# Edge ranking of a two-layer graph network: block totals, carries and final positions made on TensorE, the second ordering first, and 16 of its scatters issued before the first row gathers

## The chip, the cores and the metric

The kernel runs on one core of one Trainium2 chip. The metric is the device time of one execution in microseconds (us), the median of several runs. Times inside an execution are counted from the first instruction of its profile.

## The reference, cut to what matters

A graph with 3125 nodes of 256 features and 50000 edges passes through two graph layers, each followed by a feed-forward layer with experts. Both graph layers gather rows by one end of each edge and add them up by the other end:

```python
edge_index = jnp.stack([src, dst])          # dst arrives sorted, src doesn't
x = x + _L0_gnn_ref(_layernorm(x), ..., edge_index, edge_weight)
x = x + _L0_ffn_ref(_layernorm(x)[None], ...)[0]
x = x + _L1_gnn_ref(_layernorm(x), edge_index, ...)
x = x + _L1_ffn_ref(_layernorm(x)[None], ...)[0]
# layer 0: msg = logmap(x[src], x[dst]) * edge_weight;  agg = segment_sum(msg, dst)
# layer 1: alpha from x_h[row], x_h[col] with row, col = src, dst; out = segment_sum(messages, row)
```

So layer 0 sums by `dst` and layer 1 by `src`.

## The kernel before

**Layout.** Nodes lie in 25 blocks (NB) of 125 (BN). Edges lie as 125 partitions by 400 columns (EP, EC). For each of the two orderings (`which` 0 by `dst`, 1 by `src`) the kernel finds the position of every edge in a list sorted by block of 125 nodes. Edge payloads are then put in that order into DRAM (`buckets`), and later stages read the list in items of 256 or 512 edges that belong to one block.

**Ordering, before the change.** On VectorE (DVE) `bucket(which)` compares all keys with the 26 block bounds in one large instruction (line 1200), takes differences to get 25 0/1 planes `hot` (1202), and goes through the 25 blocks. For each, TensorE (`ranks`, lines 607 and 608) gives a column total and a count of the earlier partitions, and DVE does a scan with a running end (1211), a copy (1212), an add (1213), a product with the plane (1216) and an add into `pos_f` (1217). Each waits for the one before. Then the item tables follow from comparisons of 224 or 124 item numbers with 25 block ends on all partitions (1242 to 1256). All of `bucket(0)` and then all of `bucket(1)` stand ahead of the layer norm in DVE's program.

**What follows on DVE.** `norm_stats` (1269 and on), the normalised rows (1287), a square on ScalarE (968), a reduction (1298), which signals `table0_ready`. ScalarE then writes `table0` to DRAM (970). DVE meanwhile splits norms (1300 to 1305), prepares the bias (1309 to 1317), makes the first of three bf16 parts of the rows (1566), waits for the table to be written and makes the other two (1568 to 1572).

**The other queues.** SyncE (SP) loads inputs, waits for the positions and for `order_known` (whether `dst` was unsorted). As it is sorted here, the payload of ordering 0 goes to DRAM in one transfer (450) and the scatter of ordering 0 is skipped on both queues. Then SP reads the items' first edges into registers and loads edge items (`item_loads0`, 406). Once these are all issued it stages the scatter of ordering 1 (376, 378). GpSimd (POOL) builds constants, waits for `order_known`, then issues 448 row gathers from `table0` (537), 400 scatters of ordering 1 (521) and 496 row gathers from `table1` (560), each an indirect DMA. While POOL scatters, TensorE, ScalarE and DVE do the end of layer 0 and the first feed-forward layer, and write `table1`.

Of the kernel before, what the change touches and what calls it, by code (L numbers as in the profile page):

```python
# [10 lines left out]
I32 = mybir.dt.int32  # L11


D = 256
NB = 25
# [25 lines left out]
SUM_BANKS = 3  # L41
SC = 8
# [20 lines left out]
START = {"rank_free": 3, "hot_n0_ready": 1, "nd_read": 1, "sum_read0": SUM_BANKS, "hot_n_ready": 1, "ad_copied": 1,  # L63
# [62 lines left out]
def gnn_moe_kernel(nc, x, src, dst, edge_weight, g0_w, g0_b, sW1, sb1, sW2, sb2, sW3, sb3, eW1, eb1, eW2, eb2,  # L126
# [7 lines left out]
    with ctx:  # L134
# [35 lines left out]
        bounds = sb("bounds", [128, NB + 1])  # L170
# [10 lines left out]
        ends = sb("ends", [128, NB + 1])  # L181
        blk = [sb(f"blk{i}", [128, NB + 1]) for i in range(5)]
        pool_mark = sb("pool_mark", [1, 2])
        marks = sb("marks", [128, 20])
        blk_i = [sb(f"blk_i{i}", [128, NB], I32) for i in range(2)]
# [4 lines left out]
        stage_pos = [sb(f"stage_pos{i}", [EP, SC], I32) for i in range(2)]  # L190
        stage_pay = [sb(f"stage_pay{i}", [EP, SC * 4]) for i in range(2)]
# [22 lines left out]
        pos_f, pos_v, incl = cut(EC, EP), cut(EC, EP), cut(EC)  # L214
        item_ge = cut(NIMAX * NB).rearrange("p (i h) -> p i h", h=NB)
        ge = rows[0:EP, :, :].rearrange("p b f -> p (b f)")[:, 0:(NB + 1) * EC // 2].bitcast(BF16)
        ge = ge.rearrange("p (h t) -> p h t", t=EC)
        hot = acc[0:EP, 0:NB * EC // 2].bitcast(BF16)
        hot3 = hot.rearrange("p (h t) -> p h t", t=EC)
# [16 lines left out]
        late = sb("late", [128, 2 * 2500])  # L236
        hot_w = late[:, 0:T0 * BN].rearrange("p (j n) -> p j n", n=BN)
# [49 lines left out]
        def cut_late(*shape):  # L287
# [8 lines left out]
            if len(shape) == 3:  # L296
# [22 lines left out]
                 "dve_step keys_ready hot_ready rank_mm rank_free pos_ready items_ready staged_0 staged_1 "  # L319
# [21 lines left out]
        def _(sp):  # L341
# [28 lines left out]
            def scatter_staging(which):  # L370
# [4 lines left out]
                def step(it, par):  # L375
                    sp.dma_start(stage_pos[par][:, :], pos[which][:, bass.ds((2 * it + par) * SC, SC)])\
                      .then_inc(S[f"{staged}{par}"], 16)
                    sp.dma_start(stage_pay[par][:, 0:SC * wid],
                                 flat[:, bass.ds((2 * it + par) * (SC * wid), SC * wid)])\
                      .then_inc(S[f"{staged}{par}"], 16)  # L380

                for par in range(2):
                    step(0, par)
# [62 lines left out]
            sp.wait_ge(S["pos_ready"], 1)  # L446
            sp.wait_ge(S["order_known"], 1)
# [9 lines left out]
            sp.wait_ge(S["pos_ready"], 2)  # L457
# [15 lines left out]
        def _(pool):  # L473
# [9 lines left out]
            pool.iota(bounds[:, :], [[BN, NB + 1]], base=0, channel_multiplier=0, allow_small_or_imprecise_dtypes=True)  # L483
# [23 lines left out]

            def take_wait():

                pool.nop(nofuse=True)  # L510

            def scatter(which):

                wid = (4, 2)[which]
                staged, scattered = (("staged_", "scattered_"), ("staged1_", "scattered1_"))[which]
                with pool.Fori(0, NSC // 2) as it:
                    for par in range(2):
                        pool.wait_ge(S[f"{staged}{par}"], it * 32 + 32)
                        take_wait()
                        for c in range(SC):  # L520
                            pool.indirect_dma_start(  # L521
                                out=buckets[which], out_offset=bass.IndirectOffsetOnAxis(ap=stage_pos[par][:, c:c + 1], axis=0),
                                in_=stage_pay[par][:, c * wid:(c + 1) * wid], in_offset=None)\
                                .then_inc(S[f"{scattered}{par}"], 16)
# [47 lines left out]

            pool.wait_ge(S["order_known"], 1)
# [9 lines left out]
        def _(pe):  # L583
# [13 lines left out]

            def ranks(which):

                pe.wait_ge(S["hot_ready"], which + 1)  # L600
                with pe.Fori(0, NB // CH) as i:
                    for c in range(CH):
                        a, b = bank[2 * (c % 4)], bank[2 * (c % 4) + 1]

                        pe.wait_ge(S["rank_free"], i * CH + c + which * NB + (3 if c == 0 else 0))
                        r = hot[:, bass.ds((i * CH + c) * EC, EC)]
                        pe.matmul(a[:, 0:EC], ones_b[:, :], r, start=True, stop=True)
                        pe.matmul(b[0:EP, 0:EC], before[:, :], r, start=True, stop=True).then_inc(S["rank_mm"], 1)
# [271 lines left out]

            ranks(0)
            pe.wait_ge(S["misplaced_ready"], 1)
            pe.matmul(bank[0][:, 0:1], ones_b[:, :], misplaced_b[:, :], start=True, stop=True).then_inc(S["misplaced_mm"], 1)
            ranks(1)
# [247 lines left out]
        def _(dve):  # L1132
# [64 lines left out]
            do(dve.memset(ends[:, 0:1], 0.0))  # L1197

            def bucket(which):
                do(tt(ge, key[which].unsqueeze(1).to_broadcast([EP, NB + 1, EC]),  # L1200
                      bounds[0:EP, :].unsqueeze(2).to_broadcast([EP, NB + 1, EC]), ALU.is_ge))
                tt(hot3, ge[:, 0:NB, :], ge[:, 1:NB + 1, :], ALU.subtract).then_inc(S["hot_ready"], 1)
                do(dve.memset(pos_f, 0.0))
                with dve.Fori(0, NB // CH) as i:
                    own.enter(i, 4 * CH)
                    for c in range(CH):
                        a, b = bank[2 * (c % 4)], bank[2 * (c % 4) + 1]
                        h = i * CH + c
                        dve.wait_ge(S["rank_mm"], h + (which * NB + 1))

                        do(dve.tensor_tensor_scan(incl, a[:, 0:EC], ones_row[:, :], ends[:, bass.ds(h, 1)], ALU.add, ALU.mult))
                        do(dve.tensor_copy(ends[:, bass.ds(h + 1, 1)], incl[:, EC - 1:EC]))
                        ins = tt(pos_v, incl[0:EP, :], b[0:EP, 0:EC], ALU.add)
                        ins.then_inc(S["rank_free"], 1)
                        dve.wait_ge(S["rank_free"], h + (which * NB + 4))
                        do(tt(pos_v, pos_v, hot[:, bass.ds(h * EC, EC)], ALU.mult))
                        do(tt(pos_f, pos_f, pos_v, ALU.add))
                own.leave(NB // CH, 4 * CH)
                dve.tensor_copy(pos[which][:, :], pos_f).then_inc(S["pos_ready"], 1)
                if which == 0:  # L1220
                    do(dve.tensor_copy(next_f[:, :], next_i[:, :]))
                    tt(pos_v[:, 0:EC - 1], key[0][:, 0:EC - 1], key[0][:, 1:EC], ALU.is_gt)
                    do(tt(pos_v[:, EC - 1:EC], key[0][:, EC - 1:EC], next_f[:, :], ALU.is_gt))
                    do(dve.tensor_reduce(misplaced[:, :], pos_v, AX.X, ALU.max))
                    dve.tensor_copy(misplaced_b[:, :], misplaced[:, :]).then_inc(S["misplaced_ready"], 1)
                    dve.wait_ge(S["misplaced_mm"], 1)
                    dve.tensor_copy(misplaced_i[:, :], bank[0][:, 0:1]).then_inc(S["order_known"], 1)
                    dve.wait_ge(S["order_known"], 1)

                cnt, have, past, base, step = (v[:, :] for v in blk[0:5])  # L1230
                do(tt(cnt[:, 0:NB], ends[:, 1:], ends[:, 0:NB], ALU.subtract))
                G, NI = GS[which], NIS[which]
                nos, starts, ge_i = item_no[:, 0:NI], item_f[:, 0:NI], item_ge[:, 0:NI, :]
                do(ts(blk_i[0][:, :], cnt[:, 0:NB], float(G - 1), None, ALU.add))
                do(ts(blk_i[1][:, :], blk_i[0][:, :], LOG_GS[which], None, ALU.arith_shift_right))
                do(dve.tensor_copy(have[:, 0:NB], blk_i[1][:, :]))
                do(dve.memset(past[:, 0:1], 0.0))
                do(dve.tensor_tensor_scan(past[:, 1:], have[:, 0:NB], ones_row[:, 0:NB], 0.0, ALU.add, ALU.mult))
                do(stt(base, past, -float(G), ends[:, :], ALU.mult, ALU.add))
                do(dve.memset(step[:, NB - 1:NB], 0.0))  # L1240
                do(tt(step[:, 0:NB - 1], base[:, 1:NB], base[:, 0:NB - 1], ALU.subtract))
                do(tt(ge_i, nos.unsqueeze(2).to_broadcast([128, NI, NB]),
                      past[:, 1:].unsqueeze(1).to_broadcast([128, NI, NB]), ALU.is_ge))
                total(item_base[which][:, :], ge_i)
# [11 lines left out]
                ts(item_base[which][:, :], item_base[which][:, :], float(BN), None, ALU.mult).then_inc(S["items_ready"], 1)  # L1256
                dve.wait_ge(S["items_ready"], which + 1)

            bucket(0)
            bucket(1)  # L1260


# [699 lines left out]
```

## Time and profile before

| | us |
|---|---|
| median of 3 runs | 3282.23 (3281.31 to 3292.15) |
| the profiled execution's own time | 3287.54 |
| its span, first to last instruction | 3285.8 |
| busy in it: TensorE, DVE, ScalarE, POOL | 2240.5, 1944.1, 1229.7, 1450.6 |

An instruction's row gives its start, its duration, engine, line, what it writes and reads, and in brackets how long the engine had been idle and what ended that. The granted clock of TensorE is 1.00 at 2.4 GHz and 0.50 at 1.2 GHz.

### The profile page before, as it was taken

How to read it: one execution, taken by the hardware profiler on the slowest of the kernel's cores; microseconds unless marked ns; L12 is line 12 of the kernel's file. 1: busy time of each engine (PE TensorE's matmuls, PEld its weight loads, DVE VectorE, ACT ScalarE, POOL GpSimd, SP SyncE). 2: the span in 40 equal slices, each digit the busy share in tenths (PEclk: the TensorE clock that was granted, in tenths of full speed). 3: DMA queues.
4: the chain of work that ended last, by engine and by line, in shares of the span. 5: the costliest groups of instructions: out<-in, count | busy, mean ns of one | idle time of the engine just before them, and what ended most of it. 6: DMA issues, size and time to landing. Idle time of an engine off the chain costs nothing. (4 is left out here: it accounts for less than half of the span.)

```text
span 3285.8 us, 47942 instructions
## 1 busy us (share of the span) xinstructions
PE 2240.5 (68%) x11103; PEld 1537.5 (47%) x11104; DVE 1944.1 (59%) x6891; ACT 1229.7 (37%) x3341; POOL 1450.6 (44%) x1370
## 2 busy tenths in 40 slices
PE   1010288878862405896468888888888784999996
PEld 0000166556541303563345565666655553666664
DVE  6888466666658595224357777777776667222221
ACT  0000366666631121111146666666665552211220
POOL 1000677777768888777544444444444330000000
PEclk8555589899976756777667778787777766999998
DMA  2000244443471000000122222222223553000001
GB/s 55 10 0 15 79 104 104 101 103 99 104 66 25 2 2 3 3 2 3 39 68 62 61 65 66 65 68 66 59 66 61 53 53 65 1 0 0 0 0 39
DMA packets 147814, 151.07 MB, mean 46 GB/s; under 512 B 97655, under 2 KB 117383, under 8 KB 147716
## 3 DMA queue, kind: packets, MB, share of 16 engines
q0 software_dynamic: 58112, 126.92, 19.0%
q1 hardware_dynamic: 80230, 14.78, 2.4%
q10 hardware_dynamic: 9374, 8.39, 0.9%
q14 instruction: 76, 0.62, 0.1%
q8 instruction: 22, 0.36, 0.0%
HBM read 138.01 MB, written 10.92 MB: 45 GB/s over the span
## 5 line engine op out<-in xcount | busy, mean ns | idle before, releaser
L560 POOL DMA_INDIRECT work<-table_gnn,work x496 | 469.7, 947 | 636.6 <-PE bank L636 443.5
L537 POOL DMA_INDIRECT work<-table_gnn,pay x448 | 441.7, 986 | 513.1 <-DMA table_gnn<-rows 338.9
L521 POOL DMA_INDIRECT edges_by_src<-stage_pay,stage_pos x400 | 528.3, 1321 | 121.8 <-issue 112.4
L636 PE MATMUL bank<-work 128*125 128x260 f32 x992 | 382.3, 538 | 2.4 <-DVE work L1520 1.7
L1527 DVE TENSOR_REDUCE work<-bank 125x4 f32<-125x512 f32 x496 | 326.2, 688 | 91.7 <-PE bank L729 86.0
L671 PE MATMUL bank<-work,late 128*125 128x257 f32 x896 | 268.9, 430 | 50.2 <-DVE rows L1360 30.1
L636 PEld LDWEIGHTS bank<-work 128*125 128x125 f32 x992 | 244.1, 264 | 65.0 <-DVE work L1520 2.1
L729 PE MATMUL bank<-work,sel_head 12*125 12x128 bf16 x1984 | 253.8, 266 | 2.4 <-ACT work L938 1.1
L729 PEld LDWEIGHTS bank<-work,sel_head 12*125 12x125 bf16 x1984 | 184.6, 165 | 149.6 <-issue 123.9
L716 PE MATMUL bank<-pay,ident_b 125*125 125x512 bf16 x496 | 239.8, 504 | 20.9 <-ACT pay L1015 20.4
L1042 ACT ACTIVATE work<-work 128x65 f32<-128x65 f32 x992 | 243.4, 333 | 0.0
L938 ACT ACTIVATE work<-bank 125x512 bf16<-125x512 f32 (+2 forms) x226 | 137.1, 666 | 257.2 <-PE bank L761 197.5
L1352 DVE CUSTOM_DVE_ANT_0 bank<-work,bank 128x256 f32<-128x256 f32 x448 | 191.5, 430 | 69.0 <-DMA work<-table_gnn,pay 57.9
L761 PE MATMUL bank<-ident,work 125*128 125x125 f32 x200 | 32.7, 323 | 285.3 <-issue 121.7
L660 PE MATMUL bank<-acc_all,tmp_all 125*128 x896 | 174.8, 290 | 74.1 <-DVE pay L1352 72.9
L1062 ACT ACTIVATE work<-bank,b_s 128x375 f32<-128x375 f32 (+1 forms) x160 | 83.4, 521 | 358.4 <-PE bank L861 358.4
L671 PEld LDWEIGHTS bank<-work,late 128*125 128x125 f32 x896 | 171.0, 211 | 91.3 <-issue 44.3
L861 PE MATMUL bank<-work,acc_all 128*128 128x375 f32 (+1 forms) x640 | 212.4, 454 | 0.0
L876 PE MATMUL bank<-tmp_all,work 128*125 128x256 f32 x800 | 178.8, 382 | 6.5 <-DVE work L1919 6.5
L1919 DVE TENSOR_TENSOR work<-work,bank 128x375 f32<-128x375 f32 (+1 forms) x160 | 76.9, 481 | 155.7 <-ACT work L1062 153.7
L761 PEld LDWEIGHTS bank<-ident,work 125*128 125x128 f32 x200 | 27.2, 167 | 291.1 <-issue 122.1
L876 PEld LDWEIGHTS bank<-tmp_all,work 128*125 128x125 f32 x800 | 148.1, 188 | 32.7 <-DVE work L1919 7.9
(430 smaller groups left out, 4047.4 us busy)
## 6 DMA issues: line engine op xcount, KB each, us to landing
work<-table_gnn,work POOLq DMA_INDIRECT x496, 2.8
work<-table_gnn,pay POOLq DMA_INDIRECT x448
edges_by_src<-stage_pay,stage_pos POOLq DMA_INDIRECT x400, 2.6
pay<-edges_by_dst SPq DMA_DIRECT2D x224, 4.0 KB
table_gnn<-rows ACTq DMA_DIRECT2D x1, 3222.7 KB
table_gnn<-rows ACTq DMA_DIRECT2D x1, 3137.2 KB
x_rows<-in_x_dram SPq DMA_DIRECT2D x1, 3125.0 KB
out_dram<-x_rows SPq DMA_DIRECT2D x1, 3125.0 KB
```

What stands on the lines that cost most here:

```text
L521: pool.indirect_dma_start(out=buckets[which], out_offset=bass.IndirectOffsetOnAxis(ap=stage_pos[par][:, c:c + 1], axis=0), in_=stage_pay[p ...
L537: pool.indirect_dma_start(out=far0[slot][:, j, 0:S0], out_offset=None, in_=table0, in_offset=bass.IndirectOffsetOnAxis(ap=ebuf0[slot].bitc ...
L560: pool.indirect_dma_start(out=far1[slot][:, j, 0:S1], out_offset=None, in_=table1, in_offset=bass.IndirectOffsetOnAxis(ap=ebuf[slot].bitca ...
L636: mm = pe.matmul(bank[6 + k][0:BN, 0:SA], hot_e[slot][:, j, :], far1[slot][:, j, 0:SA], start=(jj == 0), stop=(jj == SUB - 1))
L671: mm = pe.matmul(bank[5 + (u * IPH0 + k) % SUM_BANKS][0:BN, 0:S0], hot_w[:, j, :], far0[slot][:, j, 0:S0], start=(jj == 0), stop=(jj == SU ...
L716: pe.matmul(bank[TOP_BANKS[j % 4]][0:BN, :].rearrange("p (h e) -> p h e", h=H), ident_b[0:BN, 0:BN], pen[par][:, j * 128:(j + 1) * 128].un ...
L729: mm = pe.matmul(bank[TOP_BANKS[j % 4]][0:BN, h * 128:(h + 1) * 128], sel_head[:, h, :], adT[:, j * 128:(j + 1) * 128], start=False, stop= ...
L861: mm = pe.matmul(t[:, 0:n], W1_s[:, k, m * 128:(m + 1) * 128], xT[:, k, c0:c0 + n], start=(k == 0), stop=(k == 1))
L876: pe.matmul(t[0:BN, 0:D], hid_sel[:, m, b * BN:(b + 1) * BN], W2_s[:, m, :], start=(m == 0), stop=False)
L1042: last = act.activation(part, part, ACT.Copy, scale=ad[3][:, j, h:h + 1])
L1352: dve.tensor_tensor_reduce(out=near, in0=far0[slot][:, j, 0:D], in1=near, scale=1.0, scalar=0.0, op0=ALU.mult, op1=ALU.add, accum_out=gram ...
L1527: dve.tensor_reduce(tile_max[slot][:, j, :], bank[TOP_BANKS[j % 4]][0:BN, :].rearrange("p (h e) -> p h e", h=H), AX.X, ALU.max).then_inc(S ...
```

## The change

- A block number is now worked out for each edge (`block_hots`: five instructions), and each plane is one comparison with a constant. The planes of both orderings exist at once (the second in the tile `late`).
- TensorE sums each block's plane into one row of a bank (`block_totals`: 25 matmuls into 57 rows, the total in row h and again in row 32+h). DVE scans that bank once (`block_heads`). One small matmul gives the starts of the blocks (`block_bases`). DVE adds, splits each number into its low 8 bits and the rest, both exact in bf16 (`block_carry`).
- `ranks` adds the earlier partitions' correction and the carry into the same bank (two accumulating matmuls), so that the bank holds final positions; DVE picks them with one `copy_predicated` for each block (`positions`). Six banks are in flight.
- The item tables come from matmuls too (`item_tables`), and `items` only finishes them.
- Order on DVE: planes, heads and carries of both; positions of ordering 1; then the layer norm up to `table0_ready`; then positions of ordering 0, the check of the order and both item tables.
- SP stages, and POOL issues, the first 16 scatters of ordering 1 as soon as its positions are there, ahead of `order_known` and the row gathers. The loop after the gathers does the other 384. Each ordering has its own staging tiles.
- POOL builds the small constant tables that TensorE needs (`tables`, waited for by TensorE).

```diff
+            def block_totals(which):
+                to = bank[(0, 7)[which]]
+                for h in range(NB):
+                    pe.wait_ge(S["hot_ready"], which * NB + h + 1)
+                    mm = pe.matmul(to[0:KH, 0:EC], col[:, NB - 1 - h:NB - 1 - h + KH], hot[which][:, h, :],
+                                   start=(h == 0), stop=(h == NB - 1))
...
             def ranks(which):
-                with pe.Fori(0, NB // CH) as i:
...
-                        pe.matmul(a[:, 0:EC], ones_b[:, :], r, start=True, stop=True)
-                        pe.matmul(b[0:EP, 0:EC], before[:, :], r, start=True, stop=True).then_inc(S["rank_mm"], 1)
+                pe.wait_ge(S["carry_ready"], 2)
+                for h in range(NB):
+                    g = (1 - which) * NB + h
+                    to = bank[1 + g % RANK_BANKS]
+                    pe.wait_ge(S["rank_free"], g + 1)
+                    pe.matmul(to[0:EP, 0:EC], before[:, :], hot[which][:, h, :], start=True, stop=False)
+                    pe.matmul(to[0:EP, 0:EC], row_b[:, h, :], carry[which], start=False, stop=True).then_inc(S["rank_mm"], 1)
...
+            pe.wait_ge(S["tables"], 11)
+            for which in range(2):
+                block_totals(which)
+            for which in range(2):
+                block_bases(which)
+            ranks(1)
             ranks(0)
             pe.wait_ge(S["misplaced_ready"], 1)
...
-            ranks(1)
+            item_tables(0)
+            item_tables(1)
...
+                do(ts(blk, key[which], 1.0 / BN, -0.6, ALU.mult, ALU.add))
...
+                for h in range(NB):
+                    ts(hot[which][:, h, :], blk, float(h), None, ALU.is_equal).then_inc(S["hot_ready"], 1)
...
+            def positions(which):
+                for h in range(NB):
+                    g = (1 - which) * NB + h
+                    dve.wait_ge(S["rank_mm"], g + 1)
+                    dve.wait_ge(S["rank_free"], g + RANK_BANKS)
+                    dve.copy_predicated(pos_f[which], hot[which][:, h, :].bitcast(I16), bank[1 + g % RANK_BANKS][0:EP, 0:EC])\
+                        .then_inc(S["rank_free"], 1)
+                dve.wait_ge(S["rank_free"], (1 - which) * NB + NB + RANK_BANKS)
+                dve.tensor_copy(pos[which][:, :], pos_f[which]).then_inc(S["pos_ready"], 1)
...
-            bucket(0)
-            bucket(1)
+            for which in range(2):
+                block_hots(which)
+            for which in range(2):
+                block_heads(which)
+            for which in range(2):
+                block_carry(which)
...
+            positions(1)
             norms = Count()
             dve.wait_ge(S["x_loaded"], 16)
             norm_stats()
...
             dve.tensor_reduce(rows[:, :, D], tmp3, AX.X, ALU.add).then_inc(S["table0_ready"], 1)
+            positions(0)
+            order()
+            items(0)
+            order_of_all()
+            items(1)
...
             sp.wait_ge(S["pos_ready"], 1)
+            scatter_staging(1, first=True)
+            sp.wait_ge(S["pos_ready"], 2)
             sp.wait_ge(S["order_known"], 1)
...
             sp.wait_ge(S["items_ready"], 2)
             item_loads0()
-            sp.wait_ge(S["pos_ready"], 2)
             scatter_staging(1)
...
+            scatter(1, first=True)
             pool.wait_ge(S["order_known"], 1)
```

## Rows read from the trace of the kernel before

**Rows 1.** The waits, POOL's and SP's (total us, times, longest us)

```profile
POOL work L537 <- DMA table_gnn<-rows: 338.9, 1, 338.9
SPq L449 <- DMA edges_by_dst<-pay: 7.4, 1, 7.4
```

**Rows 2.** The timeline, start of the ordering (start us, us, engine line op)

```profile
14.78 10.99 DVE L1200 TENSOR_TENSOR rows<-work,bounds 125x10400 bf16<-125x10400 f32 x1
...
43.49 0.51 PE L607 MATMUL bank<-acc_all,ones_b 125*128 x1 [0.66 <-ACT rw_T L938]
```

**Rows 3.** Groups by line and form, DVE, 0 to 283 us

```profile
L1211 DVE TENSOR_TENSOR_SCAN work<-bank,ends,ones_row 128x400 f32<-128x400 f32 x50 | 52.5, 1050 | 21.9 <-PE bank L608 18.7
...
L1213 DVE TENSOR_TENSOR work<-work,bank 125x400 f32<-125x400 f32 x50 | 28.5, 570 | 1.7
...
L1234 DVE TENSOR_SCALAR blk_i<-blk 128x25 int32<-128x25 f32 x2 | 0.4, 180 | 0.1
```

**Rows 4.** The timeline, two of the ranking matmuls

```profile
44.13 0.54 PE L607 MATMUL bank<-acc_all,ones_b 125*128 x1
...
63.91 0.34 PE L607 MATMUL bank<-acc_all,ones_b 125*128 x1 [1.10 <-DVE work L1213]
...
64.08 0.33 PE L608 MATMUL bank<-acc_all,before 125*125 x1
```

**Rows 5.** The timeline, end of the first ordering and the transfer behind it

```profile
130.51 0.37 DVE L1219 CAST pos<-work 125x400 int32<-125x400 f32 x1 [0.21 <-DVE work L1217]
...
133.87 0.34 SPq L450 DMA_DIRECT2D edges_by_dst<-pay  x1
```

**Rows 6.** The timelines of DVE, ScalarE's queue and SP, 283 to 318 us

```profile
283.27 8.26 DVE L1269 BATCH_NORM_STATS2 stats<-x_rows  x25 [0.34 <-DVE item_base L1256]
...
288.21 11.79 SPq L406 DMA_DIRECT2D pay<-edges_by_dst  x14
...
296.28 8.37 DVE L1287 TENSOR_SCALAR rows<-x_rows,sc  x25 [0.39 <-DVE sc L1282]
...
317.23 0.54 ACTq L970 DMA_DIRECT2D table_gnn<-rows  x1
```

**Rows 7.** The timeline, the rows' parts and the first gathers

```profile
323.03 3.64 DVE L1566 CAST acc_all<-rows 125x6425 bf16<-125x6425 f32 x1
...
349.66 6.85 DVE L1568 TENSOR_TENSOR rows<-rows,acc_all 125x6425 f32<-125x6425 f32 x1 [22.99 <-DMA table_gnn<-rows]
350.48 9.57 POOL L537 DMA_INDIRECT work<-table_gnn,pay  x1 [338.87 <-DMA table_gnn<-rows]
...
360.35 10.26 POOL L537 DMA_INDIRECT work<-table_gnn,pay  x1 [0.30 <-issue]
...
367.11 3.64 DVE L1571 CAST tmp_all<-rows 125x6425 bf16<-125x6425 f32 x1
```

**Rows 8.** Busy time in stretches (us; PE, PEld, DVE, ACT, POOL, granted clock, DMA share, GB/s)

```profile
320.00:330.00 10.00, 0.00 (x0) 0.00 (x0) 6.03 (x14) 0.20 (x1) 0.00 (x0) 0.50 0.34 104
...
500.00:600.00 100.00, 80.33 (x535) 59.17 (x533) 66.05 (x446) 67.06 (x184) 73.78 (x79) 0.97 0.41 105
```

**Rows 9.** Groups by line, POOL

```profile
L537 POOL DMA_INDIRECT work<-table_gnn,pay x448 | 441.7, 986 | 513.1 <-DMA table_gnn<-rows 338.9 <-issue 132.1 <-PE bank L671 41.0
```

**Rows 10.** The timelines of DVE and POOL, scatters beside DVE's first work after layer 0's edges

```profile
1008.04 9.29 DVE L1287 TENSOR_SCALAR acc_all<-x_rows,sc  x25 [0.31 <-issue]
1017.37 6.83 DVE L1657 TENSOR_TENSOR tmp_all<-acc_all,rows 125x6400 f32<-125x6400 f32 x1
...
1018.70 6.54 POOL L521 DMA_INDIRECT edges_by_src<-stage_pay,stage_pos  x1 [0.30 <-issue]
```

**Rows 11.** The timeline, end of the scatters and first gather of the second table

```profile
1612.83 0.30 ACTq L1120 DMA_DIRECT2D table_gnn<-rows  x1
...
1615.41 1.18 POOL L521 DMA_INDIRECT edges_by_src<-stage_pay,stage_pos  x1 [0.30 <-issue]
...
1647.05 0.98 POOL L560 DMA_INDIRECT work<-table_gnn,work  x1 [30.45 <-DMA table_gnn<-rows]
```

## What was predicted

> **What bounds the kernel now.** I read the page's 40 slices first, then POOL's waits, then the timelines of the two places where POOL stands still. POOL's longest wait by far is the one for the first table [rows 1]. In it DVE is the only busy engine, running a chain in which almost every instruction waits for the one before: two orderings up to 282.9, the layer norm, and at 317.23 the write of the table is issued [rows 6]. The write takes until 349.66, when DVE goes on and POOL starts to gather [rows 7]. So the time up to there is a serial sum, and what leaves it moves everything behind it.
>
> Behind it, POOL's gathers set the pace of layer 0's edges: 448 of them, 0.95 us and a gap of 0.30 each, with only 41 us of waiting for TensorE [rows 9]. The last scatter starts at 1615.41, but the write of the second table is issued at 1612.83 by the other engines' chain, and POOL stands idle for 30.45 us until that has landed [rows 11]. The scatters therefore are not what the second layer waits for. From there on nothing is changed.
>
> **The change part by part.**
>
> *Up to the positions of ordering 1.* Gone are both large comparisons (11.0 us each) and the 50 turns of scan, copy and adds [rows 2, 3]. In their place:
>
> 1. Planes. DVE starts them at 14.7 [rows 2]. 60 instructions on 400 columns cost between 0.37 (the cast) and 0.57 (the add) [rows 3, 5], so 22 to 34 us, to 37 to 49. The trace has TensorE's first ranking matmul at 43.49, released by the weights' turn and not by the planes [rows 2]. That stays, and covers the planes: at most 3 us would show, because TensorE needs them one by one. POOL's tables, some fifteen small instructions, stand beside this too.
> 2. Totals. 50 matmuls of 400 columns. The trace shows such matmuls at two speeds: 0.54 long, and 0.34 with the next one 0.17 later [rows 4]. The first two of the burst start 0.64 apart with one between them [rows 2, 4], so 0.33 each (400 columns at 1.2 GHz). All slow: 43.5 + 16.5 = 60.0. All fast: 52.0. I take 57.
> 3. Heads and carry. Per ordering a scan (1.05), some ten small instructions (0.18 and a gap of 0.04), then six on 400 columns (0.4 to 0.6). The heads of ordering 0 run beside the second totals. One head is 2.7, two carries 7.3, so carries are ready at 67 (62 to 70).
> 4. Positions of ordering 1. The trace shows no `copy_predicated`. Below, it could cost a cast's 0.37; above, the scan's 1.05. It is nearest to the add that reads a bank and SBUF, 0.57 [rows 3], and each waits for the last, so 0.61. TensorE's two matmuls for a block are 0.67 slow, 0.33 fast. 25 x 0.61 = 15.3, with the first pair (0.9) and the cast 84 (78 to 96). Before it was 282.9.
>
> *The norm.* From 282.9 to 317.23 is 34.3 [rows 6], unchanged. The 16 scatters now run beside it. Each is 1.18 and a gap of 0.30 [rows 11], so 24 us after some 5 us of staging: over by 84 + 29 = 113, before the table is ready. Without that cover they would cost those 24 us. The same normalising took 9.29 beside scatters against 8.37 alone [rows 6, 10], so I add 0.9. Table ready at 84 + 35.2 = 119, against 317.2: 198 us earlier.
>
> *Behind the table.* Positions of ordering 0 (16), the order check (2.3, as from 130.51 to the order before the transfer at 133.87, less SP's 1.0 [rows 5]), TensorE's small matmuls (2), both item tables: sixteen steps of 0.22 to 0.6, say 5. Together 25 us behind "table ready". Then come the bias instructions, 5.8, and the first cast, 3.64 [rows 7]: DVE arrives at 34.5 behind "table ready". The write lands 32.4 after it (317.23 to 349.66), so it covers all but 2.1 us of this. SP's transfer of ordering 0's payload is issued at 24 and took 7.4 alone [rows 1], so it now falls into the write. The write moved 104 GB/s at a DMA share of 0.34 [rows 8]. Were that the memory's limit, the write would end 7 us later, at 39.5; were it the queue's own, nothing. So the edge stage starts 34.5 to 39.5 behind "table ready"; I take 36, against 32.4 before. That gives back 3.6.
>
> The Trainium skill ("DMA: Bandwidth & Descriptors", Queues, rings and completion order) says that each DMA engine takes turns between the queues it has work for. With shares near a third each, that would let both run, and the stage would start at 34.5: 1.5 us less than my sum.
>
> *The first items.* SP now reads registers and loads the first slot after the transfer: 5.3 us from the tables' end to the first load, and some 0.45 for each of eight [rows 6]; landing 2 to 7 (the large transfer's 7.4 above). That is 43 to 55 behind "table ready". Before, the first gather took 9.57 and the second 10.26, ending where DVE's two subtract-and-cast pairs end, 360.2 and 370.75 [rows 7]. A gather that arrives up to 10.4 after the stage's start loses nothing, one up to 21 after it loses one gather, 1.25. At 36 + 10.4 = 46 it is about even, so 0 to 1.25; I take 0.5.
>
> *The 384 later scatters.* They end 16 x 1.48 = 24 us earlier against the second table's write, which doesn't wait for them: 0, and at most 1 us of a less crowded write.
>
> **Sum.** Stage start 119 + 36 = 155 against 349.7: 194.7 earlier, less 0.5: 194. The profiled execution took 3287.5 of its own time (span 3285.8), so 3093; it lies 5.3 above the median, so 3088 for the median. Own range: ordering at its best (78) with fast ranks 3080; totals all slow and both transfers sharing 3098.
>
> **Rivals.**
>
> - *The positions are dear.* If `copy_predicated` costs like the scan, both sets take 12 us more; the second breaks out of the write's cover by 10.5. 3088 + 22 = 3110. For it: three streams and no row. Against: nothing in it carries from column to column as the scan does.
> - *SP's chain decides.* Ten us of further lateness of the first items, beyond 21 after the stage's start, are paid one for one: 3098. For it: transfer, registers and loads now stand behind one another. Against: 15 us of slack up to there.
> - *The two slow gathers are a first-use cost.* Then the early scatters pay it, and gathers run freely from their arrival: by 21 us after the start some nine are done and not two, 7 x 1.25 = 9 us: 3079. For it: they are the first two of their kind. Against: a scatter long after them took 6.54 beside a two-input product of 6.83 [rows 10].
>
> The Trainium skill ("SBUF — State Buffer", Who interferes with whom) says that an instruction of DVE with two inputs in SBUF contends with POOL's reads, and infers that it leaves descriptor making alone. The row of 6.54 speaks against that inference; by it the slow gathers would be something else, and this rival's 3079 would hold.
>
> - *Slower: TensorE stays at its lower clock in the gather stage.* The granted clock is 0.50 while TensorE idles and 0.97 at 500 to 600, where it is busy 80 of 100 us [rows 8]. At 0.50 that work needs 80 x 0.97 / 0.50 = 155 us per 100: over the stage's 617 us (448 x 1.286 and 41 of waiting [rows 9]) 340 more, 3430. It decides against the change where the loss reaches 194, that is where 100 us become 131: at a granted clock of 0.59. For it: the pauses around the early bursts are new. Against: before, too, TensorE idles at 0.50 until the stage begins, and then gets 0.97 [rows 8].
> - *The change does nothing*: the wait for the table would have to come from something other than DVE's chain. No other engine is busy then.
>
> **How the numbers follow.** My sum 0.76; positions dear 0.09; SP's chain 0.06; first use 0.05; low clock 0.02; no change or anything else 0.02. The range 3070 to 3114 takes in all but the last two and some mishap not thought of. A change under 0.3% (10 us) can't be told from none here: faster 0.96, same 0.015, slower 0.025.
>
> **What would show it.** Right: the table's write issued near 119, POOL's wait for it near 150 with 16 scatters in front of it, DVE's first subtract near 155, the last scatter some 25 us before the second table's write. Wrong: `copy_predicated` at 1 us, first gathers much later than 10 us after the subtract starts, or 448 gathers that take longer than 617 us from first to last.

## The result, and the profile after

The changed kernel takes 3191.96 us (median of four runs, 3185.66 to 3196.85) against 3282.97: a ratio of 0.9716, 95% interval 0.969 to 0.9742. It is faster, by 91 us and not by the 194 forecast, and the time lies well above the range. The profiled execution took 3189.5 of its own time, span 3187.7, which is 98.1 less than before.

First the part that the forecast worked out. The timelines of DVE and TensorE in the changed kernel, the two orderings and the first subtraction:

```profile
63.82 0.59 PE L669 MATMUL bank<-late,before 125*125 125x400 bf16 x1 [6.39 <-DVE work L1319]
64.35 0.59 PE L670 MATMUL bank<-work 57*125 57x400 bf16 x1
64.87 0.59 PE L669 MATMUL bank<-late,before 125*125 125x400 bf16 x1
...
65.03 0.60 DVE L1331 COPY_PREDICATED work<-late,bank 125x400 f32<-125x400 int16 x1 [0.28 <-DVE work L1323]
66.02 0.60 DVE L1331 COPY_PREDICATED work<-late,bank 125x400 f32<-125x400 int16 x1 [0.39 <-PE bank L670]
67.06 0.60 DVE L1331 COPY_PREDICATED work<-late,bank 125x400 f32<-125x400 int16 x1 [0.44 <-PE bank L670]
...
90.67 0.37 DVE L1334 CAST pos<-work 125x400 int32<-125x400 f32 x1
...
147.62 0.37 DVE L1334 CAST pos<-work 125x400 int32<-125x400 f32 x1
...
162.13 3.64 DVE L1684 CAST acc_all<-rows 125x6425 bf16<-125x6425 f32 x1
165.81 6.85 DVE L1686 TENSOR_TENSOR rows<-rows,acc_all 125x6425 f32<-125x6425 f32 x1
```

Each copy into the positions takes 0.60 and then waits some 0.4 for TensorE, whose matmuls start 0.52 apart. The first subtraction (line 1686 here, 1568 in [rows 7]) stands at 165.81 instead of 349.66: 183.9 earlier. Its row names no wait, so the table had landed before.

The timelines of ScalarE's queue, SP and POOL, from the first table to the second:

```profile
95.03 1.38 POOL L560 DMA_INDIRECT edges_by_src<-stage_pay,stage_pos  x1 [75.14 <-issue]
...
117.64 1.19 POOL L560 DMA_INDIRECT edges_by_src<-stage_pay,stage_pos  x1 [0.30 <-issue]
...
126.50 0.54 ACTq L1047 DMA_DIRECT2D table_gnn<-rows  x1
...
155.59 0.35 SPq L468 DMA_DIRECT2D edges_by_dst<-pay  x1
...
177.30 9.46 POOL L585 DMA_INDIRECT work<-table_gnn,pay  x1 [58.48 <-DMA pay<-edges_by_dst]
187.07 0.96 POOL L585 DMA_INDIRECT work<-table_gnn,pay  x1 [0.30 <-issue]
...
1399.41 1.18 POOL L560 DMA_INDIRECT edges_by_src<-stage_pay,stage_pos  x1 [0.30 <-issue]
...
1412.22 0.30 ACTq L1197 DMA_DIRECT2D table_gnn<-rows  x1
...
1446.12 0.98 POOL L608 DMA_INDIRECT work<-table_gnn,work  x1 [45.53 <-DMA table_gnn<-rows]
```

The sixteen early scatters end at 118.8, before the table is ready. Only the first gather is still slow (9.46); in [rows 7] two were. The second table's write stands at 1412.22 against 1612.83 [rows 11]: by then the kernel is 200.6 ahead, more than forecast, because the stretch from the first subtraction to that write shrank from 1263.2 to 1246.4.

Then more than half of it is lost. From the first to the last gather of layer 1 the kernel before took 1074.9 us (1647.05 to 2721.96), the changed one 1177.9 (1446.12 to 2624.04). What follows the last gather takes 563.7 against 563.8. So the balance is -183.9 - 16.8 - 0.3 + 103.0 - 0.1 = -98.1. Three views show what that stage does. The waits of POOL and DVE in the changed kernel (total us, times, longest us):

```profile
POOL work L608 <- PE bank L706: 549.8, 57, 22.0
...
DVE work L1578 <- issue: 76.8, 60, 6.0
DVE work L1450 <- issue: 68.0, 19, 5.8
```

The same in the kernel before, where these lines are 560, 636, 1460 and 1332:

```profile
POOL work L560 <- PE bank L636: 443.5, 57, 21.6
...
DVE work L1460 <- issue: 46.3, 60, 0.9
...
DVE work L1332 <- issue: 12.2, 19, 0.7
```

POOL waits 106 us longer for TensorE, and DVE, which feeds TensorE, stands still 86 us longer "for nothing that the profile shows", 19 times at one line. The stage has 62 steps, three to a turn, and the loop has 19 turns. So something happens once a turn. DVE's timeline around one turn's end:

```profile
1704.12 0.69 DVE L1645 TENSOR_REDUCE work<-bank 125x4 f32<-125x512 f32 x1 [0.43 <-PE bank L799]
1707.99 0.17 DVE L1450 TENSOR_TENSOR work<-item_base,work 128x8 f32<-128x8 f32 x1 [3.17 <-issue]
1710.33 0.17 DVE L1578 TENSOR_SCALAR work<-a_src 125x4 f32 x1 [2.17 <-issue]
```

And the page's row of the instruction queue (packets, MB, share), in the changed kernel:

```profile
q14 instruction: 169, 1.38, 0.2%
```

Before it was 76. Nearly all the new packets, of 8 KB each, lie in this stage: 97, against 5 before. Their starts in the same turn, from the trace's DMA packets and counted like the rows above:

```
1705.21  1707.68  1710.13  1733.21  1755.64
```

The first comes when DVE falls idle, the second when the first wait ends, the third when the second wait ends. DVE jumps back to the top of its loop and its instructions are not there. The packets don't name their engine, so this is a theory up to here; the experiments test it.

The compiled program gives the sizes. DVE's loop for layer 1 has 277 instructions of 64 bytes (the trace has 278 records from one jump back to the next), so a piece of 8 KB holds 128, and the loop begins 43 instructions further on than before, because the new ordering is written out where the old one was a loop. Six instructions of the loop stand ahead of line 1450's and thirteen ahead of line 1578's first; one stall comes before each, so the piece ends between them. With the six packets that layer 0's longer loop (482 instructions, five pieces) fetches per turn in both kernels, that places the beginning of layer 1's loop at 118 to 121 of 128, and in the kernel before at 75 to 78. From 75 the loop lies in three pieces, from 118 in four.

### The profile page after: what moved, and what is told of

It reads as the page before. It is cut to its first block and busy times, and to the rows that moved or that the text cites. A ratio compares the mean times of both kernels' runs of the same rounds, so it can differ in the third digit from the quotient of the medians.

```text
span 3187.7 us, 47462 instructions
## 1 busy us (share of the span) xinstructions
PE 2296.8 (72%) x11163; PEld 1556.5 (49%) x11164; DVE 1787.2 (56%) x6768; ACT 1231.6 (39%) x3341; POOL 1451.6 (46%) x1382
## 3 DMA queue, kind: packets, MB, share of 16 engines
q14 instruction: 169, 1.38, 0.2%
## 5 line engine op out<-in xcount | busy, mean ns | idle before, releaser
L585 POOL DMA_INDIRECT work<-table_gnn,pay x448 | 432.2, 965 | 220.0 <-issue 133.6
L741 PE MATMUL bank<-work,late 128*125 128x257 f32 x896 | 262.1, 421 | 51.6 <-DVE rows L1478 32.2
L799 PEld LDWEIGHTS bank<-work,sel_head 12*125 12x125 bf16 x1984 | 198.6, 177 | 161.6 <-issue 142.2
L799 PE MATMUL bank<-work,sel_head 12*125 12x128 bf16 x1984 | 270.6, 279 | 2.1 <-ACT work L1015 1.1
L786 PE MATMUL bank<-pay,ident_b 125*125 125x512 bf16 x496 | 252.3, 529 | 21.3 <-ACT pay L1092 21.2
L1092 ACT ACTIVATE pay<-bank 125x512 bf16<-125x512 f32 x124 | 67.3, 594 | 251.2 <-PE bank L696 251.2
```

The costliest lines, as they stand in the source:

```text
L585: pool.indirect_dma_start(out=far0[slot][:, j, 0:S0], out_offset=None, in_=table0, in_offset=bass.IndirectOffsetOnAxis(ap=ebuf0[slot].bitc ...
L741: mm = pe.matmul(bank[5 + (u * IPH0 + k) % SUM_BANKS][0:BN, 0:S0], hot_w[:, j, :], far0[slot][:, j, 0:S0], start=(jj == 0), stop=(jj == SU ...
L786: pe.matmul(bank[TOP_BANKS[j % 4]][0:BN, :].rearrange("p (h e) -> p h e", h=H), ident_b[0:BN, 0:BN], pen[par][:, j * 128:(j + 1) * 128].un ...
L799: mm = pe.matmul(bank[TOP_BANKS[j % 4]][0:BN, h * 128:(h + 1) * 128], sel_head[:, h, :], adT[:, j * 128:(j + 1) * 128], start=False, stop= ...
```

## The experiments

All begin from the changed kernel unless another is named.

**A few VectorE instructions more.** DVE stands still for 10.3 us at its start, until the edges are loaded and POOL's constants are made (the latter end last by the trace). So instructions put there cost next to no time but push all later code on: the first subtraction stays between 165.1 and 167.5 in the changed kernel with 4 to 119 of them, against 165.8 without. The edit, with 4, 24 or 85 of them, and 40 in the kernel before:

```diff
                 dve.memset(marks[:, k:k + 1], 0.0).then_inc(S[name], v)
+            for k in range(24):
+                dve.memset(acc[0:1, k:k + 1], 0.0)
```

> The changed kernel with 4 small VectorE instructions more at its start, where VectorE waits 10.3 us for the edges. Theory (place of the code): VectorE's loop of layer 1's edge stage is 277 instructions long and, in the changed kernel, begins a few instructions before the end of a piece of 128 (8 KB, the size of the packets on the instruction queue), so that each turn touches four pieces and has to fetch its first ones again. Four instructions more leave it there: about 3192 us, the stage (first to last gather of layer 1) 1178 us, some 170 instruction packets. Rival (the data's place, the clock or the early scatters make that stage longer): 3192 too. Rival (any instruction more at the start shifts the time): something else than 3192.

Measured: 3195.71 us, ratio 0.9717 (0.969 to 0.9744), the stage 1174.7, 97 packets in it. The loop's first wait is now one of 5.4 us instead of 3.2 and 2.2.

> The same with 24 such instructions. Theory (place of the code): the loop of layer 1 now begins some 15 instructions into a piece and lies in three pieces, as in the kernel before; its stalls go, the stage takes 1075 us again, and the time is 3192 - 103 = 3089 us. The longer loop of layer 0 stays as it is in the changed kernel. Rival (data, clock, scatters): 3192, stage 1178.

Measured: 3089.78 us, ratio 0.9401 (0.9375 to 0.9428); the stage 1064.1, with 7 packets. The page's row of the instruction queue, and the waits:

```profile
q14 instruction: 78, 0.64, 0.1%
```

```profile
POOL work L608 <- PE bank L706: 432.0, 57, 21.3
...
DVE work L1580 <- issue: 46.0, 59, 0.9
...
DVE work L1452 <- issue: 12.6, 19, 0.7
```

Twenty-four instructions that compute nothing take off 102 us, and the three waits stand where they stood before the change. Data, order and scatters are those of the changed kernel, so these rivals fall.

> The same with 85 such instructions, 42 + 43: by the compiled lengths both edge loops of VectorE then stand to the pieces of 128 exactly as in the kernel before (43 instructions fewer there, 128 apart). Theory (place of the code): layer 1's stage at 1075 us as with 24, but layer 0's loop again begins just before the end of a piece and pays a second fetch per turn, which accounts for the 17 us that the changed kernel gained between the first subtraction and the second table's write: 3089 + 17 = 3106 us. Rival (the 17 us have to do with the 16 scatters fewer): 3089. Rival (data, clock, scatters for both): 3192.

Measured: 3113.53 us, ratio 0.9478 (0.9445 to 0.9511). The stage took 1074.2, and the stretch from the first subtraction (167.16) to the second table's write (1425.2) 1258.0, against 1246.4 in the changed kernel. A wait is back that the kernel before had too (`DVE pay L1352 <- issue: 8.9, 7, 1.6` there) and the changed kernel and the one with 24 more don't have:

```profile
DVE pay L1472 <- issue: 8.0, 7, 1.9
```

So up to 9 of the unforeseen 16.8 us are the place of layer 0's loop. The stretch itself can't show more: it took 1251.3 with 24 more, and 1246.5 to 1259.1 in the three experiments below that begin from that kernel, all with layer 0's loop in the same place. The rest of the 16.8 stays open. With both loops placed as before, the medians differ by 176.5 (3290.04 for the kernel before beside it). The profiled span, 3100.2, is 185.6 below that of before, but it belongs to the fastest of the four executions. So 8 to 18 of the forecast's 194 are missing.

> The kernel before, nothing of the change in it, with 40 such instructions at VectorE's start. Theory (place of the code): both loops stand to the pieces as in the changed kernel, within 3 instructions: layer 1's stage 1178 us instead of 1075, layer 0's 17 us shorter: 3283 + 103 - 17 = 3369 us. Rival (data, clock, scatters of the changed kernel): 3283, nothing changes.

Measured: 3361.25 us, ratio 1.0209 (1.0182 to 1.0236). The old kernel gets slower by 71 us through forty idle instructions. Its stage takes 1170.7 instead of 1074.9, and the stretch to the second table's write 1241.3 instead of 1263.2. Layer 1's loop lies as in the changed kernel, but layer 0's doesn't quite: it fetched five packets a turn here and six there, so the shorter stretch is not the changed kernel's one for one. The page's row of the instruction queue and the waits:

```profile
q14 instruction: 161, 1.31, 0.1%
```

```profile
POOL work L560 <- PE bank L636: 541.1, 57, 21.9
...
DVE work L1462 <- issue: 67.8, 60, 5.8
DVE work L1334 <- issue: 65.3, 19, 5.6
```

**Where the edge lies.** The same edit with 112 and 119.

> The changed kernel with 112 small VectorE instructions more at its start. The loop of layer 1 then begins 102 to 105 instructions into a piece of 128 and by the count of 277 just ends within the third piece (379 to 382 of 384). Theory (three pieces stay, four do not): no fetches within the stage, 1075 us from the first to the last gather of layer 1, 3090 us. Rival (what costs is a loop that begins late in a piece): the stage lies between 1075 and 1178, as VectorE finds only some 25 instructions in its first piece.

Measured: 3074.29 us (one run), the stage 1060.3 with 6 packets.

> The same with 119: the loop begins 109 to 112 instructions into a piece and its last 2 to 5 instructions reach into a fourth. Theory (three pieces stay, four do not): five fetches a turn and the stage at 1165 to 1180 us, 3180 to 3195 us in all, for seven instructions more than in the run before. Rival (the stall grows gradually with the place): the same as that run within 10 us.

Measured: 3189.24 us (one run), the stage 1176.9 with 96 packets. Seven instructions turn the one into the other: 115 us between these two runs, and 96 from the median of six with 112 more further down (3093.62). The rival of a gradual loss falls. What counts is whether the last instructions of the loop reach a fourth piece.

The Trainium skill ("Runtime: NRT & Kernel Launch", Instruction fetch mechanics) says that most engines hold 32 KiB of instructions, refilled in order ahead of use, and that a taken branch to code outside that window makes the engine wait for a fetch. The trace fits a window of that size: a loop that touches three pieces of 8 KB fetches none, layer 1's in four pieces fetches five a turn, layer 0's five in four pieces and six in five. That is always one more than it touches, as if four pieces were held, one of them fetched ahead; the window itself shows in no run. The page's blocks are of 16 KiB, and there the two differ. In blocks of 256 the loop would lie in two blocks either in the changed kernel or with 119 more, whichever way the count begins. A window of two such blocks would hold it there, and both stall.

**Without the early scatters.** This begins from the kernel with 24 more, to be clear of the stalls.

```diff
-            scatter_staging(1, first=True)
...
-            scatter(1, first=True)
...
-                if which == 0 or first:
+                if True:
```

> The changed kernel with the 24 instructions more, and without the early scatters: all 400 are issued at their old place, between the gathers of layer 0 and after them. Forecast's term (the 16 early scatters are hidden, and the second table does not wait for the last scatter): the same time as with 24 instructions more, 3090 us, with the normalising at 8.4 instead of 9.4 us and the last scatter some 24 us later. Rival (the end of the scatters matters): 24 us more, 3114. Rival (the early scatters hold up the norm and the table's write): 1 to 5 us less, 3085.

Measured: 3103.83 us, ratio 0.9422 (0.9393 to 0.9451), which can't be told from 0.9401. The normalising took 8.38 instead of 9.44, the table's write was issued at 124.5 instead of 126.0, and the last scatter came at 1425.5 instead of 1399.8, 6.8 behind the second table's write. The first gather of the second table stood 34.6 behind that write's issue, against 33.9 with the early scatters, so the rival of 24 us falls. The forecast's two small terms (1 us more for the norm, nothing for the scatters) hold to within that.

**Why the ranking matmuls start 0.52 apart.** Fifty matmuls of 400 columns more, in TensorE's idle time (again from the kernel with 24 more). `two` are weights of 125 rows, `mix` of 125 and 57, `low` of 57:

```diff
+                        for kind, pair in (("apart", two), ("apart", mix), ("same", two), ("apart", low), ("apart", two[0:1] * 2)):
+                            for k in range(10):
+                                lhs, rhs = pair[k % 2]
+                                pe.matmul(bank[0 if kind == "same" else 7 * (k % 2)][0:EP, 0:EC], lhs, rhs,
+                                          start=(kind == "apart" or k % 2 == 0), stop=(kind == "apart" or k % 2 == 1))
```

> The changed kernel with the 24 instructions more, and with 50 matmuls of 400 columns more on TensorE while it waits for the first table, into banks that nobody reads: ten each of (1) two weights of 125 rows in turn, each product in its own bank, as in the kernel before; (2) weights of 125 and 57 rows in turn, each in its own bank; (3) two weights of 125 rows in turn, both added into one bank; (4) two weights of 57 rows in turn, own banks; (5) one weight of 125 rows throughout. It asks why the ranking matmuls start 0.52 us apart instead of 0.33. Theory A (the change between 125 and 57 rows keeps the next weights from loading beside the matmul): 0.52 in (2), 0.33 elsewhere. Theory B (two matmuls that add into one bank): 0.52 in (3), 0.33 elsewhere. Theory C (neither, the waits for semaphores at each pair): 0.33 everywhere. Theory D (every matmul is that slow at this clock): 0.52 everywhere. The matmuls fill 17 to 26 us of the 30 in which TensorE waits, so the time stays at 3090 us.

Measured: 3099.87 us (one run). TensorE's timeline, a few of each kind (the granted clock is 0.50 from 93 to 97 and 0.94 from 97 to 105):

```profile
95.86 0.54 PE L673 MATMUL bank<-acc_all,ones_b 125*125 125x400 bf16 x1
96.19 0.54 PE L673 MATMUL bank<-acc_all,before 125*125 125x400 bf16 x1
...
98.65 0.38 PE L673 MATMUL bank<-work 57*125 57x400 bf16 x1
98.96 0.38 PE L673 MATMUL bank<-acc_all,before 125*125 125x400 bf16 x1
...
102.01 0.33 PE L673 MATMUL bank<-acc_all,ones_b 125*125 125x400 bf16 x1
102.18 0.33 PE L673 MATMUL bank<-acc_all,before 125*125 125x400 bf16 x1
...
103.28 1.90 PE L673 MATMUL bank<-work 57*125 57x400 bf16 x10
105.12 1.91 PE L673 MATMUL bank<-acc_all,before 125*125 125x400 bf16 x10
```

Two weights of 125 rows in turn start 0.33 apart, and 0.17 once the clock has risen, in two banks or in one. Ten with 57 rows take 1.84 in all. Only where 125 and 57 rows alternate is it 0.31, at a granted clock of 1.00; at 0.50 that is the 0.52 of the kernel. Theory A holds. The weight loads show the same. In the changed kernel the load of line 670 starts together with its own matmul (64.35 above). In the kernel before, the load of line 608 starts with the matmul of line 607, 0.30 ahead of its own:

```profile
64.35 0.18 PEld L670 LDWEIGHTS bank<-work 57*125 57x125 bf16 x1 [0.34 <-issue]
```

```profile
43.49 0.51 PE L607 MATMUL bank<-acc_all,ones_b 125*128 x1 [0.66 <-ACT rw_T L938]
43.49 0.20 PEld L608 LDWEIGHTS bank<-acc_all,before 125*125 125x125 bf16 x1
43.79 0.54 PE L608 MATMUL bank<-acc_all,before 125*125 x1
```

The expected "0.33" and "0.52" were given for the lower clock; it had risen by then.

> The changed kernel with the 24 instructions more, and the second ranking matmul of each block widened from 57 to 125 rows (carry and its selecting table padded with zeros), so that both weights have 125 rows. Theory A (a change of the row count keeps the weights from loading early): the matmuls start 0.33 us apart at the granted clock of 0.5 or 0.17 at the full one, the copies into the positions follow each other at 0.64 to 0.67 us instead of 1.04; ordering 1's positions end 9 us earlier and ordering 0's another 4 us, the first subtraction stands near 152 instead of 165, and the time is 3090 - 13 = 3077 us. Rival (VectorE's copies are the limit of the pitch, or both matmuls into one bank): 1.04 stays, 3090.

```diff
-        carry = [cut(EC // 2, KH, BF16) for _ in range(2)]
-        row_b = cut(NB * BN // 2 + 1, KH, BF16)[:, 0:NB * BN].rearrange("p (h m) -> p h m", m=BN)
+        carry = [cut(EC // 2, EP, BF16) for _ in range(2)]
+        row_b = cut(NB * BN // 2 + 1, EP, BF16)[:, 0:NB * BN].rearrange("p (h m) -> p h m", m=BN)
...
+            table(pool.memset(row_b, 0.0))
-            table(pool.tensor_copy(row_b, row_sel.unsqueeze(2).to_broadcast([KH, NB, BN])))
+            table(pool.tensor_copy(row_b[0:KH], row_sel.unsqueeze(2).to_broadcast([KH, NB, BN])))
```

DVE's timeline in it, both sets of copies and the first subtraction, and POOL's first two gathers:

```profile
64.14 17.54 DVE L1334 COPY_PREDICATED work<-late,bank 125x400 f32<-125x400 int16 x25
...
117.34 17.51 DVE L1334 COPY_PREDICATED work<-acc_all,bank 125x400 f32<-125x400 int16 x25
...
156.56 6.85 DVE L1689 TENSOR_TENSOR rows<-rows,acc_all 125x6425 f32<-125x6425 f32 x1 [3.50 <-DMA table_gnn<-rows]
```

```profile
166.18 1.50 POOL L586 DMA_INDIRECT work<-table_gnn,pay  x1 [56.39 <-DMA pay<-edges_by_dst]
167.99 9.52 POOL L586 DMA_INDIRECT work<-table_gnn,pay  x1 [0.30 <-issue]
```

The copies now follow each other at 0.70, close to the expected 0.64 to 0.67. TensorE's matmuls start 0.33 apart up to 67.5 and 0.17 behind that: here the granted clock rose (0.50 from 63 to 67, 1.00 from 68 to 82), where with alternating rows it stayed at 0.50 from 63 to 92. The table's write is issued 8.5 us earlier (117.5), and DVE again waits for it, 3.50: the subtraction stands 39.1 behind the write's issue, against 32.4 in the kernel before. The transfer of ordering 0's payload, issued at 142.9, now falls into the end of the write. The first gather starts at 166.2 instead of 176.8. But the time is 3096.61 us, ratio 0.9405 (0.9373 to 0.9437): the expected 13 us did not show. So both were timed beside each other, with 112 instructions more each.

> The changed kernel with 112 small VectorE instructions more, timed beside the next kernel on one chip. Layer 1's loop lies in three pieces and layer 0's in four instead of five. Theory (layer 0's loop pays one late fetch a turn either way): 3090 us, as with 24 more. Rival (four pieces are better than five there as well): some 10 us less, 3080.

> The same with the second ranking matmul widened to 125 rows. With 24 instructions more this brought the first gather 10.6 us forward, but the second table's write was issued only 0.8 us earlier. Theory (what is gained ahead of the first gather is kept): 10 us less than the kernel beside it. Rival (layer 0's stage gives it back, its length is set by something that did not move): the same as the kernel beside it within 3 us, and a stage from the first to the last gather of layer 0 some 8 us longer.

Measured: 3093.62 us, 0.9395 (0.937 to 0.942), and 3088.99, 0.9381 (0.9354 to 0.9407). The first gather stood 9.5 us earlier and the second table's write 16.6, but the intervals overlap: whether the expected 10 us were gained stays open, and so does whether layer 0 is better in four pieces. The kernels with 24, with 112, and with 112 and 125 rows are all 6% faster than before and can't be told apart.

## Why the prediction was wrong, step by step

**The step that failed** is "From there on nothing is changed", and with it the rule that what leaves the serial part "moves everything behind it". No instruction behind the second table's write was changed, but DVE's were moved by 43 places, and layer 1's stage grew by 103 us. The forecast looked for a lower granted clock as the danger there, and had no rival for the place of the code. With it undone (24 more) the kernel takes 3089.78, within 2 us of the 3088 forecast. Part of that nearness is luck: layer 0's loop lies better than in the kernel before. With 85 more both loops lie as before, and the gain is 176.5 by the medians and 185.6 by the profiled span instead of 194.

**A term that was mis-sized.** "TensorE's two matmuls for a block are 0.67 slow, 0.33 fast" came from rows in which both weights have 125 rows [rows 2, 4]. The pair is 1.045 at the lower clock. So ordering 1 was done, cast included, at 91.0 and not at 84 although the carries came 3 us early, the table's write was issued at 126.5 and not 119, and ordering 0's positions took 21 and not 16, the first six blocks being ready beforehand. The clock did not rise in those bursts: granted 0.50 from 64 to 92 although TensorE's rows show it at work throughout. That is 11 us, 183.9 instead of 194.7.

**Right.** Planes and totals stay hidden (first total at 44.27, against 43.49 in [rows 2]), and the carries are done at 63.8 (62 to 70 forecast). `copy_predicated` costs 0.60 (0.57 taken, 0.37 to 1.05 the bounds), so the positions were not dear in themselves. The scatters fit beside the norm, which costs 1.06 us more (0.9 taken), and their earlier end brings nothing that can be measured. The stage starts 39.3 behind the write's issue (36 taken, 34.5 to 39.5 given), but DVE's own chain sets it, not the shared write. With DVE's chain shorter (both weights of 125 rows), the write sets it at 39.1: of the forecast's two cases, 34.5 and 39.5, that is the upper one, so 36 would have been too low even with the positions in time. The first gather stands 50.8 behind (43 to 55), and one gather is lost in the first conversion.

**The rivals.** SP's chain did not decide: the gather came 11.5 after the subtraction, within the 21 given. (Its eight loads stand 0.54 apart in both kernels and not 0.45, which is 0.7 us.) A first-use cost is refuted: a scatter came first, took 1.38, and the first gather still took 9.46, beside DVE's second pair of subtraction and cast; without early scatters it takes 9.22. And where both weights have 125 rows, the first gather took 1.50 and the second, beside that pair, 9.52. The lower clock in layer 0's gather stage did not come: granted 0.91 from 177 to 770, against 0.89 from 350 to 965 before.

## What to carry to other kernels

Before forecasting that "nothing behind this changes", ask whether any engine's code gets longer or shorter ahead of a loop that can come to lie in one piece of code more (here, in four pieces of 8 KB and not three); count the loop's instructions in the compiled program, and look in the trace whether instruction packets recur with each turn. A wait on "issue" that comes once a turn, with packets of the instruction queue at the same times, is the sign, and a few idle instructions ahead of the loop are both the test and the cure. And a matmul's price is taken from rows of its own shape: the count of contraction rows decided whether weights loaded beside the matmul before.

## What the runs showed of the hardware that was not expected

- A DVE loop of 277 instructions ran without fetches from 14, 75 and 102 of 128, and fetched five pieces of 8 KB a turn from 109, 115, 118 and 122. The numbers are the lower ends of the ranges above. In the four kernels that fetched, DVE's waits on "issue" at the two lines are 67 to 91 us more than before over the 19 turns, and the stage is 96 to 103 us longer. In the nine profiles without fetches the stage takes 1060 to 1095 us, in these four 1171 to 1178, so the step is clear of that spread. The rest may go with TensorE's clock: over some 1000 us of the stage 0.73 is granted in the changed kernel and 0.76 before.
- Weights that alternate between 125 and 57 rows start matmuls of 400 columns 0.52 us apart at the lower clock and 0.31 at the full one, against 0.33 and 0.17 for equal rows.
- The granted clock in layer 1's stage differs from one execution of a program to the next, and the stage with it. The program with 112 more took 1060.3 in one profile and 1094.7 in another. The windows (busy time of PE, PEld, DVE, ACT, POOL, then granted clock, DMA share, GB/s) from 1500 to 1900 us, first the one, then the other:

```profile
1500.00:1900.00 400.00, 351.51 (x1948) 243.73 (x1946) 306.66 (x1079) 258.81 (x780) 185.33 (x196) 0.80 0.25 67
```

```profile
1500.00:1900.00 400.00, 351.36 (x1865) 238.44 (x1862) 293.37 (x1017) 249.88 (x754) 176.71 (x187) 0.75 0.24 63
```

TensorE is busy for the same 351 us in both, yet gets through 1948 matmuls in one and 1865 in the other. That spread of 34 us is why a gain of 10 us ahead of the stage can't be read from the time.
